# VectorE block transposes for the attention result, and a new order of the image stage

### What is the reference?

```python
h = tok_ref(x)                      # x plus four shifted copies, 16 x 16 patches, layernorm, linear to 192
def attn_ref(x):                    # x = layernorm(h)
    q, k, v = split(x @ qkv_weight.T)          # 12 heads of 16
    q = layer_norm(q) * SCALE;  k = layer_norm(k)
    attn = softmax(einsum('bhnd,bhmd->bhnm', q, k))
    out = einsum('bhnm,bhmd->bhnd', attn, v)   # then tokens x 192
    return out @ proj_weight.T
h = h + attn_ref(layernorm(h))
h = h + ffn_ref(layernorm(h))       # gate by the mean token, one expert: linear, gelu, linear
```

### What does the change do?

The weighted values no longer go through TensorE twice. VectorE turns each O bank (224 columns, the last 28 set to one once) in blocks of 32 x 32, so that the tokens of a block stand on 32 partitions, one quadrant for each head of the group, with the head's 32 rows as columns. The sums are inverted and the product is written to W; its high and low f16 parts go side by side into the 32 columns of a block, and one VectorE transpose turns all 21 blocks of columns back. The projection then contracts over 128 rows (four heads, high and low), against weights that are held twice, with the same number of matmuls. The weights come in 24 loads in place of one. W's order is new: the turned second norm of an image goes before the normalization of the next image's attention. The lists of TensorE, VectorE, ScalarE and GpSimd are in a new order.

```diff
-        proj_w = take(KC, 2, NKC, D, dt=F16)
+        proj_w = take(128, 2, 3, D, dt=F16)
...
-        oT = take(128, 3, G)
-        rden = take(T, 2, HEADS)
-        attn = take(T, 2, D)
-        aT = take(KC, 2, NKC * G, dt=F16)
+        o_turned = take(128, 3, BLOCKS, 32)
+        a_split = take(128, 3, BLOCKS, 32, dt=F16)
+        aT = take(128, 3, BLOCKS * 32, dt=F16)
...
+        a_den = W[:, 384:384 + 3 * BLOCKS].rearrange("p (g b) -> p g b", g=3)
+        attn = W[:, 0:3 * BLOCKS * HD].rearrange("p (g b e) -> p g b e", g=3, e=HD)
...
-                sp.dma_start(proj_raw, projW).then_inc(weights_in, 16)
+                for h in range(HEADS):
+                    g, q = divmod(h, 4)
+                    k, at = divmod(h * HD, KC)
+                    for half in range(2):
+                        sp.dma_start(proj_raw[32 * q + HD * half:32 * q + HD * (half + 1), g],
+                                     projW[at:at + HD, k]).then_inc(weights_in, 16)
...
-            def o_copy(im, d, g):
-                wait(act, o_ready[g], im.upto(d))
-                wait(act, o_tokens, im.upto(d - 1))
-                act.copy(oT[:, g, :], o_bank(im.slot(d), g)[:, 0:G]).then_inc(o_out[g], 1)
...
             def high_a(im, d):
-                high(W, aT, S_ACT / SS, aT_ready, [(proj_ready, im.upto(d - 1))], aT_high, im, d)
+                wait(act, attn_ready, im.upto(d))
+                wait(act, aT_ready, im.upto(d - 1))
+                act.activation(a_split[:, :, :, 0:HD], attn, ACT.Copy, scale=S_ACT / SS).then_inc(a_high, 1)
...
+            def turn_o(im, d, g):
+                wait(dve, o_ready[g], im.upto(d))
+                wait(dve, attn_ready, im.upto(d - 1))
+                dve.transpose(o_turned[:, g].rearrange("p b e -> p (b e)"),
+                              o_bank(im.slot(d), g)[:, 0:BLOCKS * 32]).then_inc(o_out[g], 1)
...
             def norm_attn(im, d):
-                wait(dve, o_tokens, im.upto(d))
-                wait(dve, aT_ready, im.upto(d - 1))
...
+                for g in range(3):
+                    wait(dve, o_out[g], im.upto(d))
+                wait(dve, y2T_split, im.upto(d - 1))
+                dve.reciprocal(a_den, o_turned[:, :, :, HD]).then_inc(den_inv, 1)
                 wait(dve, den_inv, im.upto(d))
...
+                dve.tensor_tensor(attn, o_turned[:, :, :, 0:HD], a_den.unsqueeze(3).to_broadcast([128, 3, BLOCKS, HD]),
+                                  ALU.mult).then_inc(attn_ready, 1)
...
             def low_a(im, d):
-                low(W, aT, S_ACT / SS, aT_high, aT_split, im, d)
+                wait(dve, a_high, im.upto(d))
+                dve.scalar_tensor_tensor(a_split[:, :, :, HD:2 * HD], attn, S_ACT / SS, a_split[:, :, :, 0:HD],
+                                         ALU.mult, ALU.subtract).then_inc(a_low, 1)
...
+            def turn_a(im, d):
+                wait(dve, a_low, im.upto(d))
+                wait(dve, proj_ready, im.upto(d - 1))
+                dve.transpose(aT.rearrange("p g t -> p (g t)"),
+                              a_split.rearrange("p g b e -> p (g b e)")).then_inc(aT_ready, 1)
...
-            def turn_o(im, d):
-                wait(pe, o_out[2], im.upto(d))
-                wait(pe, h1_ready, im.upto(d - 1))
-                for j, dst in enumerate((W, o_bank(im.slot(d), 2))):
-                    for g in range(3):
-                        last = pe.transpose(dst[0:T, g * 128:(g + 1) * 128], oT[:, g, j * T:(j + 1) * T], ident[:, :])
-                last.then_inc(o_tokens, 1)
...
-            def turn_a(im, d):
-                wait(pe, attn_ready, im.upto(d))
-                wait(pe, y2T_split, im.upto(d - 1))
-                for k in range(NKC):
-                    for j in range(2):
-                        last = pe.transpose(W[0:KC, k * G + j * T:k * G + (j + 1) * T],
-                                            attn[:, j, k * KC:(k + 1) * KC], ident[0:T, 0:T])
-                last.then_inc(aT_ready, 1)
...
             def project_mm(im, d):
-                wait(pe, aT_split, im.upto(d))
+                wait(pe, aT_ready, im.upto(d))
                 for j in range(2):
-                    last = split_product(W[0:T, j * D:(j + 1) * D],
-                                         lambda a, k: aT[:, a, k * G + j * T:k * G + (j + 1) * T],
-                                         lambda b, k: proj_w[:, b, k], slice(0, D), NKC)
+                    pairs = [(g, b) for g in range(3) for b in range(2)]
+                    for n, (g, b) in enumerate(pairs):
+                        last = pe.matmul(W[0:T, j * D:(j + 1) * D], aT[:, g, j * T:(j + 1) * T], proj_w[:, b, g],
+                                         start=(n == 0), stop=(n == 5))
                 last.then_inc(proj_ready, 1)
...
             def turn_y2(im, d):
                 wait(pe, y2_ready, im.upto(d))
-                if im.has(d + 1):
-                    wait(pe, attn_ready, im.upto(d + 1))
```

More of the change, by code:

```diff
@@ L90, in build_vit @@
     OPP = SIDE + 1
+    BLOCKS = (G + 31) // 32
     h1_dram = nc.dram_tensor("h1_scratch", [B, T, 2 * D], F32).ap()
@@ L186, in build_vit @@
         qkv_gs = take(128, 2, 2 * HEADS)
-        proj_raw = take(KC, NKC, D)
+        proj_raw = take(128, 3, D)
         used[0] = after_images
@@ L276, in build_vit @@
         o_out = [sem(f"o_out{g}") for g in range(3)]
-        o_tokens = sem("o_tokens")
         den_inv = sem("den_inv")
         attn_ready = sem("attn_ready")
+        a_high = sem("a_high")
+        a_low = sem("a_low")
         aT_ready = sem("aT_ready")
-        aT_high = sem("aT_high")
-        aT_split = sem("aT_split")
         proj_ready = sem("proj_ready")
@@ L325, in build_vit @@
         CONSTS = 5
-        BLANKS = 6
+        WEIGHTS = 6 + 2 * HEADS
+        BLANKS = 8
         LEAD_IN, LAG = 6, 2
@@ L590, in step @@
             def step(im):
+                add_own(im, 3)
+                add_rows(im, 4)
                 root_tokens(im, 1)
-                add_rows(im, 5)
-                add_cols(im, 5)
+                sum_squares(im, 2)
                 shift_normed_tokens(im, 1)
+                add_cols(im, 4)
                 root_h1(im, -2)
                 root_normed_tokens(im, 1)
-                add_own(im, 5)
-                sum_squares(im, 3)
             over_images(pool, step)
@@ L685, in o_copy @@
             @of_image
-            def o_copy(im, d, g):
-                wait(act, o_ready[g], im.upto(d))
-                wait(act, o_tokens, im.upto(d - 1))
-                act.copy(oT[:, g, :], o_bank(im.slot(d), g)[:, 0:G]).then_inc(o_out[g], 1)
-            @of_image
             def high_a(im, d):
-                high(W, aT, S_ACT / SS, aT_ready, [(proj_ready, im.upto(d - 1))], aT_high, im, d)
+                wait(act, attn_ready, im.upto(d))
+                wait(act, aT_ready, im.upto(d - 1))
+                act.activation(a_split[:, :, :, 0:HD], attn, ACT.Copy, scale=S_ACT / SS).then_inc(a_high, 1)
             @of_image
@@ L730, in step @@
             def step(im):
-                o_copy(im, -1, 2)
+                high_a(im, -2)
+                keys(im, 0, 0)
+                exps(im, -1, 8)
+                exps(im, -1, 9)
+                exps(im, -1, 10)
+                exps(im, -1, 11)
+                keys(im, 0, 1)
+                high_y(im, 1)
+                exps(im, 0, 0)
+                exps(im, 0, 1)
+                square_x(im, 3)
+                exps(im, 0, 2)
+                exps(im, 0, 3)
+                square_qk(im, 1, 0)
+                square_qk(im, 1, 1)
                 exps(im, 0, 4)
-                square_qk(im, 1, 0)
                 exps(im, 0, 5)
-                square_qk(im, 1, 1)
+                norm_h1(im, -2)
+                values(im, 1)
+                high_y2(im, -2)
+                high_qk(im, 1, 1)
+                high_qk(im, 1, 0)
                 exps(im, 0, 6)
                 exps(im, 0, 7)
[L738 to L757, removed]
             over_images(act, step)
@@ L806, in _ @@
                 dve.memset(blank, 0.0).then_inc(blanks_ready, 1)
-            dve.wait_ge(blanks_ready, BLANKS - 2)
+            dve.wait_ge(blanks_ready, BLANKS - 4)
             for s in range(2):
                 dve.memset(val[s][:, :, :, HD:HD + 1], 1.0).then_inc(blanks_ready, 1)
+            for s in range(2):
+                dve.memset(O[s][:, G:BLOCKS * 32], 1.0).then_inc(blanks_ready, 1)
             for s in range(4):
@@ L822, in _ @@
                 tok_full[:, :, 0:D], ALU.mult, ALU.add))
-            dve.wait_ge(weights_in, 16 * 7)
+            dve.wait_ge(weights_in, WEIGHTS * 16)
             dve.tensor_tensor(tok_bias, Y[0:T, 0:D], tok_b, ALU.add).then_inc(patch_weights_ready, 1)
@@ L974, in norm_attn @@
             @of_image
-            def norm_attn(im, d):
-                wait(dve, o_tokens, im.upto(d))
-                wait(dve, aT_ready, im.upto(d - 1))
```

(50 more changed lines are left out.)

### What did one profiled run look like?

The page is one execution under the profiler, slowest core; times in us unless marked ns, Lnnn a source line. Parts: engine busy times, 40 slices in busy tenths (PEclk is TensorE's granted clock), DMA queues, the critical chain, the costliest instruction groups (busy, mean ns, idle before and its releaser), DMA issues.

```text
span 1509.6 us, 45829 instructions
## 1 busy us (share of the span) xinstructions
PE 1427.9 (95%) x15528; PEld 1176.7 (78%) x15528; DVE 1116.1 (74%) x3327; ACT 1063.7 (70%) x2569; POOL 853.6 (57%) x914
## 2 busy tenths in 40 slices
PE   2799999999999999999999999999766999999998
PEld 2577777777777777777777777777545999999998
DVE  7377777777777777777777777776736777777777
ACT  0378888888888888888888888887633555555554
POOL 7778878878888888888888888872100000000000
PEclk7699999999999999999999999999857999999999
DMA  5422332332432332323323333320112233333332
GB/s 196 132 77 92 124 96 88 122 96 87 125 93 90 123 92 91 121 92 93 120 92 96 117 92 98 114 60 20 57 56 56 83 89 88 88 84 83 86 88 76
DMA packets 75920, 142.53 MB, mean 94 GB/s; under 512 B 10519, under 2 KB 58585, under 8 KB 75835
## 3 DMA queue, kind: packets, MB, share of 16 engines
q1 hardware_dynamic: 75868, 141.87, 30.8%
HBM read 109.72 MB, written 32.11 MB: 94 GB/s over the span
## 4 chain that ended last, share of the span: by engine, by line
PE 92%; POOL 3%; DVE 2%; ACT 1%; issue 1%; DMA 1%; SPq 0%; POOLq 0%; DVEq 0%; ACTq 0%
PE bank L1193 25%; PE bank L1219 17%; PE bank L1435 13%; PE bank L1320 10%; PE bank L1297 7%; PE bank L1280 5%; PE bank L1184 5%; PE bank L1332 3%; PE bank L1242 2%; PE bank L1364 2%; PE bank L1342 1%; PE bank L1230 1%; POOL arena L518 1%; POOL arena L537 1%; POOL arena L529 1%
## 5 line engine op out<-in xcount | busy, mean ns | idle before, releaser
L1193 PE MATMUL bank<-arena 128*128 128x196 f16 (+5 forms) x3200 | 433.1, 269 | 6.0 <-DVE arena L913 3.1
L681 ACT ACTIVATE arena<-bank 98x392 f32<-98x392 f32 x768 | 355.0, 499 | 108.4 <-PE bank L1297 108.4
L1193 PEld LDWEIGHTS bank<-arena 128*128 128x128 f16 (+3 forms) x3200 | 295.1, 108 | 95.9 <-issue 43.7
L1219 PE MATMUL bank<-arena 128*98 128x193 f32 x1536 | 276.7, 337 | 0.0
L1219 PEld LDWEIGHTS bank<-arena 128*98 128x98 f32 x1536 | 255.5, 170 | 2.5
L1435 PE MATMUL bank<-arena 128*98 128x192 f16 x2304 | 221.0, 246 | 0.0
L1435 PEld LDWEIGHTS bank<-arena 128*98 128x98 f16 x2304 | 198.8, 124 | 0.0
L518 POOL TENSOR_TENSOR arena<-arena 128x1260 f32<-128x1260 f32 x64 | 184.5, 2883 | 6.9 <-DMA arena<-in_own 6.9
L775 ACT ACTIVATE arena<-arena 128x392 f16<-128x392 f32 x192 | 101.8, 530 | 103.8 <-PE bank L1435 103.7
L537 POOL TENSOR_TENSOR arena<-arena 128x1176 f32<-128x1176 f32 x64 | 174.0, 2718 | 0.3
L1320 PE MATMUL bank<-arena 98*32 98x196 f32 x3072 | 157.7, 339 | 0.0
(11 more groups left out here) (120 smaller groups left out, 2350.7 us busy)
## 6 DMA issues: line engine op xcount, KB each, us to landing
arena<-in_opposite SPq DMA_DIRECT2D x64, 675.0 KB, 4.5
arena<-in_own SPq DMA_DIRECT2D x64, 588.0 KB, 5.6
h_scratch<-arena SPq DMA_DIRECT2D x64, 147.0 KB
arena<-h_scratch SPq DMA_DIRECT2D x64, 147.0 KB
out<-arena SPq DMA_DIRECT2D x64, 147.0 KB
y_scratch<-arena SPq DMA_DIRECT2D x128, 49.0 KB, 1.9
y_scratch<-arena SPq DMA_DIRECT2D x64, 98.0 KB, 2.1
arena<-y_scratch SPq DMA_DIRECT2D x64, 98.0 KB, 2.4
```

What stands on the lines that cost most here:

```text
L681: last = act.activation(prob[h], S[h % 2][0:T, 0:2 * G], ACT.Exp, scale=HD ** 0.5 / (S_QK * S_QK))
L1193: last = pe.matmul(dst, left(x_half, w_half, chunk, slice(0, rows)), right(x_half, w_half, chunk, slice(0, rows)), start=(n == 0), stop=(n ...
L1219: last = pe.matmul(X[0:T, j * (D + 1):(j + 1) * (D + 1)], xcat[s][:, c, j * T:(j + 1) * T], tok_full[:, c], start=(c == 0), stop=(c == CB ...
```

### What were the times without the change?

| | us |
|---|---|
| median of 3 runs | 1509.61 (1506.45 to 1511.24) |
| the profiled execution's own time | 1511.42 |
| its span | 1509.6 |
| TensorE busy in the span | 1427.9 (95%) |
| VectorE busy | 1116.1 (74%) |
| ScalarE busy | 1063.7 (70%) |
| GpSimd busy | 853.6 (57%) |
| share of TensorE in the chain that ended last | 92% |

### What was predicted before the run?

The prediction took TensorE to bound the old image stage and VectorE, at 15.1 us an image, the changed one. It summed 1509.6 - 58 + 10 + 4 to about 1465 us, between 1428 and 1515.

### What happened to the run time?

Run time went up by 16.0%.

The changed kernel takes 1752.18 us (median of 4 runs, 1748.86 to 1756.67) against 1510.42 us for the kernel before in the same comparison: a ratio of 1.1598, 95% interval 1.1575 to 1.1621, so 16% slower. The profiled execution took 1752.72 us, with a span of 1750.9 us.

The account below looks back on a forecast made before the run.

Parts of the forecast that it names:

- the sum of VectorE's time: Image stage, VectorE: 12.3 us plus about 2.75 new, less 0.94 given back, comes to about 14.1 us an image.
- 10 us of waits on other engines: Shared bank's ring of attention, projection and second norm: 10 us added to the kernel for waits the order doesn't hide.
- The way to a slower kernel that was named: VectorE's waits stay unfilled: 2.3 idle us atop 14.1, 16.4 us an image, kernel about 1535 us; slower had chance 0.20.
- The lengths of the new operations: VectorE's turns, product and reciprocal: turns at 148 ns plus 1.07 ns a column, all about 2.75 us an image.
- The 4 us for 24 weight loads in place of one: Kernel start: loading weights in 24 loads instead of one adds 4 us to the kernel.
- TensorE's relief: Image stage: ten matmuls fewer take 1.36 us an image off TensorE, leaving 14.65; gain bounded at 87 us.
- the forecast's 15.1: Image stage: time per image set by VectorE, about 14.1 us plus 1 us for gaps between dependent instructions.
- the 45 us that were forecast: Whole kernel: 58 us gained, less 10 us for waits and 4 us for weight loads, from 1509.6 to about 1465.

### Why was the prediction wrong?

It forecast 1465 us, faster; the kernel takes 1752.18 us. The main cause of the measured outcome is one unchanged instruction, VectorE's copy of 128 x 2 token sums from SBUF to SBUF. The new order of the lists, GpSimd's above all, puts it beside two adds of GpSimd that follow each other without a gap, and it is held until the second ends: 3170 ns on average in place of 183. With a sum over an axis of length one in its place, on the same words and at the same point of the list, it takes 155 ns and the kernel 1477.87 us. That is 274 us less, and 2.4% faster than the kernel before (ratio 0.9763, 0.9737 to 0.979).

The step that failed is the sum of VectorE's time. It took the old 12.3 us an image, added the new operations by their lengths, and priced the new order only as 10 us of waits on other engines. This kept the length of every old instruction as it was measured in the old order. The copy's length was a property of its place, and the trace before had evidence of that: operations with SBUF inputs only took 2.4 and 2.9 us at the start of the kernel beside GpSimd's adds, and the copy itself ended 0.02 to 0.03 us behind such an add in 56 of the 64 images.

How 3 us became 5. With the sum in the copy's place an image takes 15.53 us, at a granted clock of 1.00. With the copy, 19 images pass between 416.79 and 806.56 us, 20.51 us each. Six of them ran at full clock and took 18.4 us: the difference, 2.87 us, is the hold itself, which sits between the root of queries' and keys' norms and their normalization, on the chain of steps that TensorE waits for, and is not hidden. TensorE had been idle for 1.7 to 2.1 us before these six. The other 13 came after 2.5 us of idleness, had a mean granted clock of 0.76 to 0.84 and took 21.1 to 22.1 us; spread over all 19 the slower clock adds 2.11 us an image. Of the 64 copies 56 were held. At 2.87 us each the hold makes about 160 us of the 274, and the slower clock that came with it the rest, about 115; this division is an estimate. When VectorE's hold was shorter, in the old kernel with its copy moved seven steps ahead, TensorE was idle for 0.88 us ahead of each image, the clock stayed at 1.00, and the kernel took 1579.4 us.

The way to a slower kernel that was named, VectorE's waits for other engines staying unfilled, to 1535 us, had the right engine and the wrong mechanism. VectorE's loss stands inside one of its own instructions, not in waits between engines: when ScalarE was freed of its wait for the copy by a second buffer, the kernel stayed at 1755.17 us, and ScalarE's 70 idle us between 400 and 800 us moved from one of its operations to the next.

What held. The lengths of the new operations, priced by their columns, were right: 400 ns for the turned bank against an estimated 0.39 us, 868 ns against 0.87, 511 against 0.51; only the reciprocal was under-priced, 286 ns against the old one's 202. The 4 us for 24 weight loads in place of one don't show: the first turned queries and keys start at 65.89 us, at 66.26 before. With the copy replaced VectorE needs 348.18 / (400 / 15.53) = 13.5 us an image, less than the forecast 14.1. TensorE's relief was over-priced: 1.36 us an image were taken from its busy time, the sum of its ten transposes' lengths, and with the copy replaced it is busy 15.15 us of an image, not 14.65; before it was busy for all of 16.11. In the trace of the kernel before these transposes overlap their neighbours: between 400 and 800 us the time in which nothing else runs on TensorE is 1.00 us an image, close to the 0.96 us that were gained. So the image falls to 15.53 us, near the forecast's 15.1, but with TensorE, not VectorE, nearest the limit; that the two come so close is in part luck, since VectorE was put too high and TensorE too low. The gain of the change itself, 34 us without the hold, is somewhat smaller than the 45 us that were forecast.

What stays open: GpSimd's new list, which put the second add straight behind the first, was not changed by itself, so whether that would free the copy as well is not shown.

### What carries over to other kernels?

When a change moves instructions in an engine's list, ask of each short operation between SBUF operands on VectorE what GpSimd does at that moment in the new order, and don't carry its old length over. A hold counts as busy time: look for groups whose mean grew far over their size, and compare the end of each with the ends of GpSimd's instructions. Here the tiny bookkeeping copy was better written in a form that isn't held than moved to a place that looked free in the trace: replaced it gave 1477.87 us, moved it gave 1515.96 us.

### What did the runs show of the hardware?

A VectorE copy of two floats a partition, SBUF to SBUF, was held by a GpSimd add in SBUF until 0.02 to 0.03 us after its end, in all five kernels that have the copy (0.17, 1.37, 1.91, 3.42 and 3.44 us long in one image of each). It did not get its turn between two adds that follow each other without a wait: it began 0.58 us before the end of the first and sat through all 2.86 us of the second.

Not held beside GpSimd's adds were a VectorE sum over the same two columns (149 to 156 ns in the 57 images in which it ran wholly inside an add), and the block transpose of 224 f32 columns from PSUM (404 to 417 ns in the 60 times that it ran wholly inside an add, 373 to 418 ns elsewhere). The transpose of 672 f16 columns from SBUF to SBUF never began within an add, so whether one would hold it up stays open. The other way round nothing was held: in 60 images a GpSimd add of 588 columns began within it, the transpose took 866 to 879 ns as in the other four, and the add 1.43 to 1.45 us, as long as in the kernel before (median 1.43 us). The Trainium skill, "SBUF — State Buffer", section "SBUF: two separate sides", names VectorE operations in a two-port mode or with two SBUF inputs as those that need the shared ports. The sum and the transposes have one input and were not held, so the trace agrees as far as it goes; that none of them runs in a two-port mode is not shown here.

A VectorE block transpose took 400 ns for 224 f32 columns from PSUM and 868 ns for 672 f16 columns from SBUF, on 128 partitions. A line through the two has 1.04 ns a column and a start of 0.17 us; that both kinds lie on one line was not tested.
